# A second per-tile norm inside the first feed-forward of a two-layer transformer kernel, and epsilon added by VectorE

## The diff under test

The norm n3 becomes a second `TileNorm` in the loop of `f1`. It reads and overwrites xn, a tile behind n2, and waits for GpSimd to have added the old xn to x (`also_added`). The loop gets one more round, for the transposes and the low parts of the last tile. The block `layer_norm` "n3" is gone. Beside this, in every `TileNorm` of the kernel epsilon is added by VectorE, behind a wait for its own aggregation, where GpSimd did it before.

```diff
--- before.py
+++ after.py
@@ -174,8 +174,8 @@
         self.natT, self.split, self.also = natT, split, also
         self.st, self.mv, self.rs, self.half_power = sb("st", [P, T, 6]), sb("mv", [P, T, 2]), sb("rs", [P, T]), sb("pw", [P, 1])
         (self.stats_ready, self.aggr_ready, self.var_ready, self.rstd_ready, self.norm_ready, self.turned, self.evacuated,
-         self.high_ready, self.power_ready) = (
-            sem(tag + n) for n in ("stats", "aggr", "var", "rstd", "norm", "turned", "evac", "high", "power"))
+         self.high_ready, self.power_ready, self.also_added) = (
+            sem(tag + n) for n in ("stats", "aggr", "var", "rstd", "norm", "turned", "evac", "high", "power", "also"))
 
     def transposes(self, t):
         return self.ps[:, self.banks[t % len(self.banks)], 0:D]
@@ -190,24 +190,26 @@
         self.nc.vector.bn_stats(self.st[:, t, :], self.x[:, t, :]).then_inc(self.stats_ready, 1)
         dve.wait_ge(self.stats_ready, t + 1)
         self.nc.vector.bn_aggr(self.mv[:, t, :], self.st[:, t, :]).then_inc(self.aggr_ready, 1)
+        dve.wait_ge(self.aggr_ready, t + 1)
+        self.nc.vector.tensor_scalar(self.rs[:, t:t + 1], self.mv[:, t, 1:2], EPS_LN, None, ALU.add).then_inc(self.var_ready, 1)
 
     def pool_rstd(self, pool, t):
 
         rs = self.rs[:, t:t + 1]
-        pool.wait_ge(self.aggr_ready, t + 1)
-        self.nc.gpsimd.tensor_scalar(rs, self.mv[:, t, 1:2], EPS_LN, 1.0, ALU.add, ALU.mult).then_inc(self.var_ready, 1)
         pool.wait_ge(self.var_ready, t + 1)
         self.nc.gpsimd.tensor_tensor(rs, rs, self.half_power[:], ALU.pow).then_inc(self.rstd_ready, 1)
 
-    def vector_norm(self, dve, t):
+    def vector_norm(self, dve, t, free=None):
         dve.wait_ge(self.rstd_ready, t + 1)
+        if free is not None:
+            dve.wait_ge(free, t + 1)
         self.nc.vector.tensor_scalar(self.nat[:, t, :], self.x[:, t, :], self.mv[:, t, 0:1], self.rs[:, t:t + 1],
                                      ALU.subtract, ALU.mult).then_inc(self.norm_ready, 1)
 
     def pool_also(self, pool, t):
         if self.also:
             pool.wait_ge(self.norm_ready, t + 1)
-            self.nc.gpsimd.tensor_tensor(self.x[:, t, :], self.x[:, t, :], self.nat[:, t, :], ALU.add)
+            self.nc.gpsimd.tensor_tensor(self.x[:, t, :], self.x[:, t, :], self.nat[:, t, :], ALU.add).then_inc(self.also_added, 1)
 
     def tensor_turn(self, pe, t):
         if self.natT is None and self.split is None:
@@ -886,7 +888,7 @@
                 ins.then_inc(high_ready, 1)
 
 
-def feed_forward(nc, sem, tag, x, xnT, ps, wgu, wdn, scale_gu, scale_out, tiles, norm=None, loads=(), out=None, weights=None):
+def feed_forward(nc, sem, tag, x, xnT, ps, wgu, wdn, scale_gu, scale_out, tiles, norm=None, loads=(), out=None, weights=None, second=None):
 
 
 
@@ -908,6 +910,7 @@
     ):
         norm = norm and norm(ctx, (NORM, NORM + 1))
         weights = weights and weights(ctx)
+        second = second and second(ctx, (NORM, NORM + 1))
         block = ctx.enter_context(nc.Block())
 
         @block.sync
@@ -941,7 +944,7 @@
                 last.then_inc(gu_done, 1)
             if weights:
                 weights.tensor_bias(pe, ps, NORM)
-            for n in range(T + 3):
+            for n in range(T + 4):
                 t = n
                 if t < T:
                     pe.wait_ge(h_ready, NF * (t * P // BANK + 1))
@@ -952,10 +955,12 @@
                         last = nc.tensor.matmul(ps[:, DOWN + t % 2, 0:D], hs[0:tiles[j], j, t * P:(t + 1) * P],
                                                 ws[0:tiles[j], j, :], start=(e == 0), stop=(e == len(passes) - 1))
                     last.then_inc(down_done, 1)
-                if norm and n >= 3:
+                if norm and 0 <= n - 3 < T:
                     if weights and n == 3:
                         weights.tensor_wait(pe)
                     norm.tensor_turn(pe, n - 3)
+                if second and n >= 4:
+                    second.tensor_turn(pe, n - 4)
 
         @block.scalar
         def _(act):
@@ -981,6 +986,8 @@
             for t in range(T):
                 if norm:
                     norm.scalar_evacuate(act, t)
+                if second:
+                    second.scalar_evacuate(act, t)
 
         @block.vector
         def _(dve):
@@ -1005,14 +1012,22 @@
                     norm.vector_stats(dve, n - 1, added)
                 if norm and 0 <= n - 2 < T:
                     norm.vector_norm(dve, n - 2)
-                if norm and n >= 3:
+                if second and 0 <= n - 2 < T:
+                    second.vector_stats(dve, n - 2, norm.norm_ready)
+                if norm and 0 <= n - 3 < T:
                     norm.vector_low(dve, n - 3)
+                if second and 0 <= n - 3 < T:
+                    second.vector_norm(dve, n - 3, norm.also_added)
+                if second and n >= 4:
+                    second.vector_low(dve, n - 4)
 
         @block.gpsimd
         def _(pool):
             sem.clear(pool)
             if norm:
                 norm.pool_start(pool)
+            if second:
+                second.pool_start(pool)
             for i, (n, j) in enumerate(items):
                 f = tiles[j]
                 columns = slice(n * BANK, (n + 1) * BANK)
@@ -1028,6 +1043,8 @@
                     norm.pool_rstd(pool, n - 1)
                 if norm and n >= 2:
                     norm.pool_also(pool, n - 2)
+                if second and n >= 2:
+                    second.pool_rstd(pool, n - 2)
     sem.free()
 
 
@@ -2105,9 +2122,8 @@
                     (ln[:], d["b_ln"]),
                     (w_out[:], d["b_wout"].rearrange("(k p) n -> p k n", p=P)),
                     (rope[:], d["b_rope"])),
-                    weights=lambda ctx: SplitWeights(nc, sem, ctx, "b", d["b_win"], raw, wp, ln[:, 0, :], ln[:, 1, :], bias_cols, bias_row))
-                with nc.sbuf_tensor("b_xn", [P, T, D], F32) as xnn:
-                    layer_norm(nc, sem, "n3", xn, xnn, None, ps, ident, split=xp)
+                    weights=lambda ctx: SplitWeights(nc, sem, ctx, "b", d["b_win"], raw, wp, ln[:, 0, :], ln[:, 1, :], bias_cols, bias_row),
+                    second=lambda ctx, banks: TileNorm(nc, sem, ctx, "n3", xn, xn, ps, ident, banks, split=xp))
                 dense_attention(nc, sem, "b", d, x, xp, xn, arena, ps, ident, None, wp, w_out, bias_cols, bias_row, None,
                                 rope, False, norm("n4", split=xp))
             feed_forward(nc, sem, "f2", x, xp, ps, wgu, wdn, scale_gu, scale_out, feed_tiles, norm("n5", natT=xnT))
```

## The program it belongs to

```python
def _layernorm(x, axis=-1, eps=1e-05):
    m = jnp.mean(x, axis=axis, keepdims=True)
    v = jnp.var(x, axis=axis, keepdims=True)
    return (x - m) / jnp.sqrt(v + eps)
...
x = x + _L0_attn_a_ref(_layernorm(x), ...)   # sparse and local attention
x = x + _L0_ffn_ref(_layernorm(x), ...)      # f1
x = x + _L0_attn_b_ref(_layernorm(x), ...)   # dense attention, norms its input again (gain, shift)
x = x + _L0_ffn_ref(_layernorm(x), ...)      # f2
x = x + _L1_attn_a_ref(_layernorm(x), ...)   # lightning attention
x = x + _L1_ffn_ref(_layernorm(x), ...)      # f4
x = x + _L1_attn_b_ref(_layernorm(x), ...)   # causal dense attention
x = x + _L1_ffn_ref(_layernorm(x), ...)      # f5
```

## The kernel as it stood

| | |
|---|---|
| time before, median of 3 runs | 1577.5 us (1576.89 to 1578.81) |
| profiled execution | 1575.84 us, its span 1574.1 us |
| busy share of the span | PE 87%, DVE 63%, ACT 53%, POOL 30% |
| f1, loop over tiles: one VectorE scaling to the next (706.30, 709.18) | 2.88 us |
| granted TensorE clock, 700 to 709 / 720 to 726 / 729 to 733 / 733 to 740 us | 1.00 / 0.50 / 0.57 / 1.00 |
| POOL power of one tile's variance, 128x1 | 0.55 us |
| POOL epsilon of one tile's variance, 128x1 | 0.19 us |

### Profiler output for the unedited kernel

How to read it: one execution, slowest core, us unless ns; L and a number is a source line. 1 busy time by engine, 2 the same in 40 slices (tenths; PEclk the granted TensorE clock), 3 DMA queues, 4 the chain that set the end, 5 groups by cost and what they waited for, 6 DMA issues and landing times. The chain is left out here.

```text
span 1574.1 us, 27301 instructions
## 1 busy us (share of the span) xinstructions
PE 1361.7 (87%) x9094; PEld 1010.9 (64%) x9094; DVE 994.5 (63%) x3032; ACT 838.1 (53%) x2498; POOL 472.5 (30%) x844
## 2 busy tenths in 40 slices
PE   2599999999999894996799999798797995999789
PEld 1488888888888781795444444586454863445467
DVE  4699999999999425425669994424266344677241
ACT  2388888888888401511037778343584410257731
POOL 3344444444444112345100000343121440023343
PEclk9799999999999996997759999899797997589999
DMA  4000010000000002100640000003000105400000
GB/s 172 1 31 16 15 30 15 20 25 15 29 17 2 1 0 85 68 1 5 90 66 2 2 2 2 1 1 98 0 2 3 39 4 83 75 2 3 2 1 27
DMA packets 23874, 41.56 MB, mean 26 GB/s; under 512 B 5200, under 2 KB 18272, under 8 KB 22880
## 3 DMA queue, kind: packets, MB, share of 16 engines
q1 hardware_dynamic: 23776, 40.29, 10.8%
HBM read 26.38 MB, written 1.05 MB: 17 GB/s over the span
## 5 line engine op out<-in xcount | busy, mean ns | idle before, releaser
L1960 ACT ACTIVATE arena<-ps 128x512 f32<-128x512 f32 (+3 forms) x384 | 184.4, 583 | 54.4 <-PE ps L1758 54.3
L1875 DVE TENSOR_REDUCE btlow<-ps 128x1 f32<-128x512 f32 x256 | 159.6, 683 | 34.0 <-PE ps L1749 33.9
L753 ACT ACTIVATE h_probs<-h_probs,h_recip 128x256 f32<-128x256 f32 (+1 forms) x256 | 107.8, 468 | 36.7 <-DVE h_recip L632 32.9
L683 POOL TENSOR_TENSOR xn<-xn,h_cross 128x128 f32<-128x128 f32 x128 | 65.6, 512 | 197.1 <-DVE h_cross L615 197.1
L613 DVE SCALAR_TENSOR_TENSOR xn<-h_qkv,h_rs,arena 128x128 f32<-128x128 f32 x256 | 107.6, 420 | 2.3 <-POOL h_rs L690 2.3
L1749 PE MATMUL ps<-btst 48*128 48x512 f32 x256 | 85.6, 479 | 14.0 <-DMA btst<-arena 7.9
L690 POOL TENSOR_TENSOR h_rs<-h_ms,a_power 128x2 f32<-128x2 f32 x128 | 90.6, 708 | 10.0
L538 PE MATMUL ps<-ident,h_probs 128*128 128x128 f32 x432 | 72.4, 283 | 18.5 <-ACT h_probs L753 17.7
L519 PE MATMUL ps<-a_wh,xl 128*128 128x384 f32 x256 | 83.4, 407 | 0.9 <-PEq L285 0.9
L744 ACT ACTIVATE xn<-h_qkv 128x128 f32<-128x128 f32 x256 | 78.8, 325 | 4.6 <-DVE h_qkv L604 4.6
L939 PE MATMUL ps<-xh,f_gul 128*128 128x512 f32 x224 | 72.2, 405 | 5.7 <-PEq L1981 2.4
(11 more groups left out here) (388 smaller groups left out, 3605.6 us busy)
## 6 DMA issues: line engine op xcount, KB each, us to landing
a_w<-in_wqkv SPq DMA_DIRECT2D x16, 384.0 KB, 3.2
btst<-arena SPq DMA_DIRECT2D x48, 128.0 KB, 4.4
ctst<-arena SPq DMA_DIRECT2D x48, 128.0 KB, 4.3
a_bias<-in_bqkv SPq DMA_DIRECT2D x16, 192.0 KB, 3.2
a_wo<-in_wo SPq DMA_DIRECT2D x1, 2048.0 KB, 11.7
f_raw<-in_w_gu SPq DMA_DIRECT2D x4, 512.0 KB, 9.8
i_gu<-in_wq_gu SPq DMA_DIRECT2D x1, 1408.0 KB, 6.0
arena<-in_b_win SPq DMA_DIRECT2D x1, 1280.0 KB, 7.0
```

Source lines behind the costliest of these rows:

```text
L753: ins = nc.scalar.activation(probs[:, m % 2, c0:c1], probs[:, m % 2, c0:c1], ACT.Copy, scale=recip[:, m % 2, j:j + 1])
L1875: nc.vector.tensor_reduce(tops[:, h, t, c:c + 1], scores, AX.X, ALU.max).then_inc(piece_read, 1)
L1960: nc.scalar.activation(probs[b % PROBS][:, e, c0:BANK], ps[:, BANK_OF["st", i], c0:BANK], ACT.Exp, scale=float(DH) ** -0.5).then_inc(exp_r ...
```

## A guess before measuring

TensorE was taken to bound f1's loop, VectorE the output projections. Terms: -6.0 (f1) + 2.2 (projections) + 0.3 (heads and lightning) = -3.5 us, giving 1574.0 us, range 1570.8 to 1577.2.

## On the chip

The kernel now needs 0.53% less time.

The kernel takes 1568.9 us after the change (median of 5 runs, 1567.2 to 1569.9) against 1576.9 us before (5 runs, 1575.6 to 1578.8). The ratio is 0.9947, interval 0.9933 to 0.9962: faster by 8.4 us (6.0 to 10.6).

A forecast was written before the change was run, and what follows sets the result against it.

The forecast's parts named there:

- The main cause: Ahead of the dense attention: the second norm fills VectorE's idle 1.49 us per round of f1's TensorE-bound loop.
- The saving at that place: Between f1's loop and the attention: first matmul near 720.3 instead of 726.29, 6.0 us saved.
- Rounds: In f1's loop: a full round holds 3.1 us of VectorE against 2.88 us of TensorE plus about 0.3 for transposes.
- The distances that the prediction lists: VectorE start distances: statistics 0.44 us, aggregation 0.22 with its wait, epsilon 0.07, normalisation 0.41, low part and scaling about 0.35 each.
- The loss in the output projections: Two output projections, back to back on VectorE: 1.5 us more each, 0.2 to 0.4 given back, together 2.2 us lost.
- 0.19 us of added VectorE time: Every tile and norm: waiting for its own aggregation and adding epsilon cost VectorE 0.19 us more.
- Half clock at the attention's start: Ahead of the attention: the clock stood at 0.5 before and was expected there again.
- The ends of the second and fourth feed-forwards: Ends of f2 and f4: should come out even.
- The 0.3 us charged to heads and lightning attention: Heads and lightning attention: 0.3 us lost together.

## Looking back

### Why the prediction had the right sign and too small a size

**The main cause, as forecast.** The kernel got faster because the second norm ahead of the dense attention, which had a block of its own, now runs in the idle time of VectorE within the tile loop of the first feed-forward (f1). Between that loop's last scaling and the attention's first matmul TensorE had been busy for 4.9 of 17.1 us. With the whole change the stretch from the loop's first scaling to the attention's first matmul fell from 37.3 to 31.0 us; with the join alone, epsilon left on GpSimd, it was 32.4 us, and the kernel took 0.9973 of the time before (0.9962 to 0.9984).

**The saving at that place: right.** It was worked out as 6.0 us, with the first matmul at 720.3 us; the trace has 5.9 us and 720.39, and 6.3 us counted from the loop's first scaling, which came 0.36 us later in that trace. Rounds were put at 3.1 us of VectorE; in the loop the scalings stood 3.10 us apart (704.17, 707.27, 710.37), the last two rounds without a gap on VectorE. The distances that the prediction lists add up to only 2.98 us for two norms, a scaling and a low part; in the trace a normalisation holds 0.44 us where statistics wait for it, and the low part 0.43 us. The loop grew by 0.83 us where 0.9 was computed, and 10.0 us behind its last scaling came as computed.

**The loss in the output projections: the step that failed.** The prediction charged 0.19 us of added VectorE time to each of eight tiles, gave back 0.2 to 0.4 us at the end, and had both projections 2.2 us longer (these terms give 2.2 to 2.6). They were 0.29 us shorter and 0.20 us longer, and the 0.20 us hide behind TensorE's clock: in layer 1 the projection's opening, ahead of its first normalisation, took 0.6 us more at a granted clock of 0.60 against 0.71. Behind the opening both were shorter, by 0.30 and 0.40 us. With epsilon moved and nothing else that part was 0.47 and 0.23 us shorter than before, and the kernel took 0.9992 of the time before (0.9979 to 1.0005), where the prediction's terms give 1.0016. Between the join alone and the whole change, which differ in epsilon only, it was 0.37 and 0.39 us. So in these three comparisons both projections together gained about 0.7 us by epsilon's move, against 2.2 us lost as forecast. A fourth, on a later occasion, with epsilon moved in f1 only against the whole change, had 0.24 us less in layer 0 and 0.21 us more in layer 1: no gain, and no loss of that size either.

The 0.19 us themselves were right. What the sum left out is that VectorE's normalisation had been paying for GpSimd. It took 0.49 us (median) before, twice 0.81 us when it began within 0.1 us behind a GpSimd addition, and 0.405 us after. In the projection no semaphore makes it wait for that addition; the trace of the kernel before had 0.49 us in the projection and 0.40 us in the separate norm block, where no addition ran beside, and that difference was there to be read. The durations follow the overlap closely: the normalisation ends 0.15 us behind the end of the addition that was running when it began, or 0.405 us after its own start, whichever is later. This fits, to 0.03 us, all 140 normalisations of this size read in f1, at the end of f4 and in both projections, in the traces before, of the whole change, of the join alone and of the kernel with one more GpSimd operation. The profile's spans on GpSimd are rough, so the 0.15 us is a distance between records. Without epsilon GpSimd's addition stands 0.58 us ahead of the normalisation in a steady round, was 0.39, and the 0.14 us of overlap that are left cost nothing.

So a steady round grew by 0.11 us, not 0.19, over only three rounds or so, and the two rounds with slow normalisations shrank by 0.33 and 0.23 us. That GpSimd's load does this was shown from the other side: one GpSimd operation per tile that nobody waits for, added to the whole change, brought 0.79 and 0.59 us back in the projection and raised the second norm's median in f1 from 0.46 to 0.70 us, and f1 from 31.0 to 32.6 us; there the power comes later too, so not all of the 1.6 us is the coupling.

The Trainium skill, in SBUF — State Buffer, section "Who interferes with whom", says that VectorE in a two-port mode, which a `tensor_scalar` can enter, and GpSimd take the same pair of SBUF ports in turn, the later one waiting for the other's whole instruction. The trace agrees that the later one is held until the other ends: the normalisation that began at 999.14 us ended at 999.95, just behind the addition's end at 999.79. Which mode it ran in, no trace shows. It ended only 0.16 us behind the addition, less than the 0.405 us that it takes alone, so here the wait costs about 0.4 us and not the 0.65 us that were left of the addition.

**Small terms.** Half clock at the attention's start was forecast and came (0.50), 0.8 us shorter than before, which is 0.4 us (an estimate) that the sum did not have. The ends of the second and fourth feed-forwards (f2, f4) came out even, as forecast: f2's eight aggregations span 18.6 us before and 18.7 after, and from the first aggregation of the norm in f4 to the next attention's first matmul it was 25.11 us before and 25.13 after. The 0.3 us charged to heads and lightning attention does not show: the heads' norm takes 44.8 us from its first aggregation to the start of its last normalisation in both; lightning's eight aggregations span 48.0 us before and 47.5 after, and 48.0 again in a second trace of the whole change. Epsilon's move helps the join itself: in f1 it was worth 1.4 us with the join and 0.6 us without. With the join alone GpSimd works without a gap, 3.2 us a round against 3.1 us from one scaling to the next, and falls behind; nearly all of the 1.4 us lie behind the last scaling (11.4 us against 10.0), where three normalisations took 0.80 us.

**What the traces and the times leave open.** f1's 6.3 us and up to 0.7 us of the projections make 6.3 to 7.0 us. The first comparison gave 8.4 us (6.0 to 10.6), a second 5.0 us (3.0 to 7.2); both intervals hold that. With 0.7 us gained in the projections where 2.2 were charged, the prediction's sum would have come to -6.4 us and 1571.1 us (an estimate), still 2.2 us above the measured median. Part of the difference is the runs' own: the opening of lightning attention, from the last aggregation of f2's norm to the first of lightning's own, whose code but for one tile's epsilon no variant touches, took 85.2 us in three traces and 87.2 to 87.7 us in four others, with 85.2 and 87.2 for one and the same kernel, the whole change. The times of one kernel move with the granted clock too: of 29 executions of the kernel before, the six above 1577 us had a mean of 0.914 to 0.917, the four below 1572 us 0.921 to 0.924. Which size within 5 to 8 us is the true one isn't settled.

### What to carry to other kernels

Work moved into an engine's idle time behind a slower engine costs what the loop's rounds grow by: here 17 us behind the loop became 10 us, for a loop 0.8 us longer, and start distances from the trace foretold the stretch within 0.3 us. Before charging a small operation to a busy engine, compare the duration of its other operations in stages where its neighbour is busy and where it is idle; a difference (0.49 against 0.40 us) tells that load taken off the neighbour can come back, and how the two overlap tells how much. A GpSimd operation can delay VectorE without any wait between them. A small difference between two traces in a stage that opens at a changing clock, as the 0.6 us of one projection here, is compared behind that opening.

### What the runs showed of the hardware

- A 128x256 normalisation on VectorE takes 0.40 us alone and 0.79 to 0.81 us when it starts 0.06 to 0.09 us behind a GpSimd addition of 128x256; started 0.28 us behind, 0.59 us; 0.39 us behind, 0.49 us; 0.58 us behind, 0.405 us again. While it is held it ends 0.15 us behind the addition.
- GpSimd is held too: its 128x1 power takes 0.55 us, and 0.60 or 0.65 us where it starts beside a running VectorE normalisation (991.39 and 997.90 us in the kernel after); both times it ends 0.40 us behind the normalisation's end.
- A GpSimd power does not hold VectorE's normalisation as an addition does: normalisations that started 0.10 and 0.14 us behind a GpSimd power took 0.38 us (701.53 and 704.79 us with the join alone).
- VectorE's 128x1 addition takes 0.15 us and its successor starts 0.07 us behind its start; GpSimd's takes 0.19 us, and the power that needs its result starts 0.27 us behind its start (1001.50 and 1001.77 us before).
